# Ids of the first one-hot table loaded first, residues amid the masks, no filling matmuls, and one last block of 64 samples

## The chip, the cores and the metric

One core of a Trainium2 chip runs the kernel. The metric is the device time of one execution in microseconds, as the median of several runs. The engines are TensorE (PE, its weight loads PEld), VectorE (DVE), ScalarE (ACT), GpSimd (POOL) and SyncE (SP), which issues most loads.

## The reference

For 512 samples, 26 embedding rows of 128 float32 values are looked up in 26 tables (1,000 to 125,000 rows), a dense row is added as the 27th feature, all 351 pairwise dot products of the 27 are taken, and with the dense row they go through a small network:

```python
e = jnp.stack([tbl_0[ids[:, 0]], ..., tbl_25[ids[:, 25]]], axis=1)   # 512 x 26 x 128
combined = jnp.concatenate([e, r_dense_x[:, None, :]], axis=1)
z = jnp.einsum('bfd,bgd->bfg', combined, combined)[:, TRIU_I, TRIU_J]  # 351 pairs
h = jnp.concatenate([z, r_dense_x], axis=1)                          # 479
h = jnp.maximum(h @ W_top1 + b_top1, 0.0)                            # 512
h = jnp.maximum(h @ W_top2 + b_top2, 0.0)                            # 256
y = h @ W_top3
```

## The kernel before

**One-hot tables.** Ten small tables (8 or 10 chunks of 128 rows each, 86 chunks in all) are not gathered but multiplied by masks. SP broadcasts a table's ids to all partitions (`hot_raw`, 256 KB) and loads the table (`tab`, 512 or 640 KB). ScalarE shifts the ids (`shift`, L366) and cuts the table to a high part (`high`, L377, two halves `h`). VectorE makes a mask of 128x512 for each chunk (`make_mask`, L312) and the residue `low` = table minus high (`make_low`, L321), once for each half. In `one_hot` TensorE multiplies each chunk's high part (L449) and low part (L453) with its mask, adding up in PSUM; two chunks are one piece, 43 pieces in all. ScalarE copies a finished table to `emb` (L381). The three buffers of `hot_raw` and `tab` and the 14 of `mask` are rings: SP waits for shifts and residues of three tables before.

**Gathered tables.** GpSimd gathers the other 16 tables with 64 indirect transfers (L288), 128 rows each, eight samples. They go in 18 steps: 15 of four gathers, one of two, and two of one. For each step TensorE transposes the rows (L464), ScalarE copies them to `emb` (L386), TensorE forms the dot products (`interact`: L480 for steps 0 to 7, pairs of samples; L486 for the rest), and VectorE merges them (L327, L329). The interactions need all one-hot tables.

**Network.** Samples are taken in blocks: 128, 128, 128, 64, 32, 32. For a block, VectorE and ScalarE spread the merged products to `z` (L223, two of four sample positions each, four copies for a position), TensorE runs layer 1 (L505, 64 matmuls), both engines apply the relu (L337, L394), TensorE runs layer 2 (L523), ScalarE writes `h2` (L405), TensorE runs layer 3 (L531), ScalarE copies `y` (L413), and at the end SP stores it (L272).

**Order.** `jobs()` lists the jobs of TensorE, VectorE and ScalarE with assumed durations, needs and earliest starts, and `plan()` writes out each engine's order: always the job that can start first, and of equals the one with the longest chain behind it. Where TensorE would wait long, it puts in `fill`: blank matmuls. In this kernel that is 12 at the start and 5 before layer 1 of block 2. Ahead of all stand 12 warming matmuls (L544). TensorE's order ends: ... layer 2 of block 2, transposes 14 and 15, layer 1 of block 3, interactions 14 and 15, transposes 16 and 17, layer 3 of 2, layer 2 of 3, interactions 16 and 17, layer 1 of 4, layer 3 of 3, layer 1 of 5, layer 2 of 4 and 5, layer 3 of 4 and 5. Transpose 6 stands behind piece 39 and transpose 7 behind piece 42, the last.

**At the start** SP issues the gather ids, then ids and tables; ScalarE's queue has one load, the first half of table 0. VectorE clears a blank tile and the padding of `emb` (L295), prepares the gather ids (L298, L301), and casts the row numbers (L303), which the first shift needs. Behind the tables SP loads x, the pattern of the merge, x again by rows, and the weights (L260 to L269).

Of the kernel before, what the change touches and what calls it, by code (L numbers as in the profile page):

```python
# [12 lines left out]
P = 128  # L13
# [26 lines left out]
PAIRED_STEPS = 8  # L40
# [17 lines left out]
WARM = 12  # L58
# [22 lines left out]

PAIRED_GROUPS = step_groups(PAIRED_STEPS).start

# [22 lines left out]
def tower(nc, table, gather_ids, hot_tables, hot_ids, x_t, x_rows, second, w1, w2, b2, w3, out):  # L106
    with ExitStack() as ctx:
# [28 lines left out]
        merged_pairs = sb("merged_pairs", [P, PAIRED_GROUPS, PAIR, MERGED], F32)  # L136
        merged = sb("merged", [P, B // GROUP - PAIRED_GROUPS, MERGED], F32)
# [18 lines left out]
        tab_half_in = sem("tab_half_in")  # L156
# [36 lines left out]
        def step_columns(k, first, end):  # L193

            count = len(step_groups(k))
            if k < PAIRED_STEPS:
                both = p_z[:, k % Z_RING, 0:count * PAIR * SLOTS].rearrange("p (g s c) -> p g s c", g=count, s=PAIR)
                return both[:, :, :, first:end]
            return p_z[:, k % Z_RING, 0:count * SLOTS].rearrange("p (g c) -> p g c", g=count)[:, :, first:end]

        def step_merged(k, end):

            if k < PAIRED_STEPS:
                return merged_pairs[:, step_groups(k).start:step_groups(k).stop, :, 0:end]
            return merged[:, step_groups(k).start - PAIRED_GROUPS:step_groups(k).stop - PAIRED_GROUPS, 0:end]

        def step_second(k):

            if k < PAIRED_STEPS:
                return second_sb[:, 0:len(step_groups(k))]  # L210
            return second_sb[:, 0:len(step_groups(k)), 0]

        def copy_to_z(copy, n, s, signal):

            first, end = BLOCK_AT[n] // GROUP, BLOCK_AT[n + 1] // GROUP
            if end <= PAIRED_GROUPS:
                source = merged_pairs[32 * s:32 * s + SLOTS, first:end, s % PAIR]
            else:
                source = merged[32 * s:32 * s + SLOTS, first - PAIRED_GROUPS:end - PAIRED_GROUPS]
# [73 lines left out]
        def _(dve):  # L293
            nc.vector.memset(blank[:], 0.0).then_inc(blank_ready, 1)
            nc.vector.memset(emb[:, :, SLOTS:PAD], 0.0).then_inc(pad_ready, 1)  # L295
# [6 lines left out]
            dve.wait_ge(iota_done, len(SIZES))  # L302
            nc.vector.tensor_copy(chunk_row[:], chunk_row_i[:]).then_inc(chunk_row_ready, 1)  # L303
            def make_mask(e, h):

                if h == 0:
                    dve.wait_ge(hot_ids_ready, e + 1)
                for c in range(h * HC[e] // 2, (h + 1) * HC[e] // 2):
# [46 lines left out]
        def _(act):  # L355
            act.dma_start(tab[:, 0, half(0, 0)], hot_tables[0][:, half(0, 0)]).then_inc(tab_in[0], 16)
# [12 lines left out]
            def cut_high(e, h):  # L369
# [5 lines left out]
                if e == 0 and h == 1:  # L375
                    act.wait_ge(tab_half_in, 16)
# [61 lines left out]
        def _(pe):  # L438
            def one_hot(i):

                for m in range(i * HOT_PIECE, (i + 1) * HOT_PIECE):
                    e, c = CHUNKS[m]
                    slot = e % TABLE_RING
# [5 lines left out]
                    nc.tensor.matmul(p_1[:, e % 2, :], high[:, slot, c * D:(c + 1) * D], mask[:, m % MASK_RING, :],  # L449
                                     start=(c == 0), stop=False)  # L450
                    if c in (0, HC[e] // 2):
                        pe.wait_ge(low_ready, 2 * e + 1 + (c > 0))
                    last = nc.tensor.matmul(p_1[:, e % 2, :], low[:, slot, c * D:(c + 1) * D], mask[:, m % MASK_RING, :],  # L453
                                            start=False, stop=(c == HC[e] - 1))
                    last.then_inc(chunk_done, 1)
# [11 lines left out]
            def interact(k):  # L467
# [7 lines left out]
                if k < PAIRED_STEPS:  # L475
# [59 lines left out]
            def fill(k, n):  # L535

                if k >= Z_RING:
                    pe.wait_ge(second_merged, min(k - Z_RING + 1, STEPS))
                for i in range(n):
                    nc.tensor.matmul(p_z[:, k % Z_RING, :], blank[:, 0:P], blank[:], start=True, stop=True)  # L540

# [3 lines left out]
            for what, *i in PE_ORDER:  # L545
# [12 lines left out]
                if what == "fill":  # L558
                    fill(*i)
# [17 lines left out]
def jobs():  # L577
# [8 lines left out]
    for e in range(NH):  # L586
        job(act, 0.72, [("residue", e - TABLE_RING, 1)], "shift", e, at=IDS_AT + IDS_STEP * e)
        for h in range(2):
# [3 lines left out]
            job(dve, 0.52 * n, [("shift", e), ("high", e, h), ("hot", (FIRST_CHUNK[e] + (h + 1) * n - MASK_RING - 1) // HOT_PIECE)], "residue", e, h, at=IDS_AT)  # L592
# [5 lines left out]
    for k in range(STEPS):  # L598
        n = len(step_gathers(k))
        job(pe, 0.125 * n, [("t_copy", k - T_RING)], "transpose", k, at=landing(STEP_AT[k + 1]), count=2 * n)  # L600
        job(act, 0.17 + 0.11 * n, [("transpose", k)], "t_copy", k)
        paired = k < PAIRED_STEPS
        job(pe, (0.24 if paired else 0.14) * n, [("t_copy", k), ("hot_copy", NH - 1), ("x_copy",), ("merge", k - Z_RING)], "interact", k, count=(16 if paired else 32) * n)
        job(dve, 0.22 + (0.145 if paired else 0.1) * n, [("interact", k)], "merge", k)
    for n in range(BLOCKS):
# [4 lines left out]
        for s in HIGH_QUADRANTS:  # L610
            job(act, 0.76 + 0.007 * size, merges, "spread_act", n, s)
        job(pe, LAYER_TIME[size, TILES1[n]], [("spread", n, LOW_QUADRANTS[-1]), ("spread_act", n, HIGH_QUADRANTS[-1]),
            ("layer1_low", n - L_RING), ("layer1_high", n - L_RING), ("interact", STEPS - 1) if n == BLOCKS - 2 else ("hot_copy", NH - 1)], "layer1", n, count=64 * TILES1[n])
        job(dve, 0.15 + 0.0042 * size, [("layer1", n), ("layer2", n - L_RING)], "layer1_low", n)
        job(act, 0.18 + 0.0034 * size, [("layer1", n), ("layer2", n - L_RING)], "layer1_high", n)
        job(pe, LAYER_TIME[size, TILES2[n]] / 2, [("layer1_low", n), ("layer1_high", n), ("layer3", n - 1) if n < BLOCKS - 1 else ("t_copy", STEPS - T_RING), ("y_out", y_of(n) - 1) if n < BLOCKS - 1 else None], "layer2", n, count=32 * TILES2[n])
        job(act, 0.36 + 0.0018 * size, [("layer2", n), ("layer3", n - L_RING)], "layer2_out", n)
        job(pe, 0.2, [("layer2_out", n)], "layer3", n, count=8)
    for i in range(len(Y_AT) - 1):
        job(act, 0.38, [("layer3", last_block_of_y(i))], "y_out", i)  # L620
# [3 lines left out]
def plan(fill_least=4, fill_time=0.225):  # L624
# [16 lines left out]
    free = {"PE": 6.3, "DVE": 4.5, "ACT": 5.0}  # L641
    end = {}
    order = {"PE": [], "DVE": [], "ACT": []}
    inter, fetched = 0, FETCH_AHEAD
    while len(end) < len(todo):
        best = None
        for key, (engine, time, _, at, _) in todo.items():
            if key in end or any(n not in end for n in needs[key]):
                continue
            start = max([at, free[engine]] + [end[n] + (HANDOVER if todo[n][0] != engine else 0) for n in needs[key]])  # L650
# [6 lines left out]
        if engine == "PE" and gap > fill_least * fill_time + 0.3:  # L657
            if inter < Z_RING or ("merge", inter - Z_RING) in end and end["merge", inter - Z_RING] <= free[engine]:
                order["PE"].append((free["PE"], ("fill", inter, int((gap - 0.3) / fill_time))))
# [6 lines left out]
        if key[0] == "interact":  # L666
            inter = key[1] + 1
# [68 lines left out]
```

## Time and profile before

| | |
|---|---|
| median of 3 runs | 108.7 us (108.56 to 109.25) |
| the profiled execution | 108.99 us |
| its span, first to last instruction | 107.1 us |
| TensorE / VectorE / ScalarE / GpSimd busy | 99.9 / 72.3 / 62.7 / 66.0 us |
| granted TensorE clock, mean | 1.000 |
| moved by DMA | 14.96 MB |

The busy time of TensorE overlaps itself, since matmuls are pipelined. A wait is told by the idle time ahead of an instruction and what ended it. The 1.89 us between span and time lie around the instructions.

### The profile page before, as it was taken

What the parts mean: (1) busy time and instruction counts of PE and PEld (TensorE: products, weight loads), DVE (VectorE), ACT (ScalarE), POOL (GpSimd) and SP (SyncE); (2) the same over time, 40 slices, a digit from 0 to 9 for tenths busy, and PEclk for the clock granted to TensorE, in tenths of its full rate; (3) what the DMA queues carried; (4) which work ended last, traced back from release to release, by engine and by line L of the source; (5) the groups of instructions that cost most, each with busy time, mean ns of one, the idle gap of its engine ahead of it and who ended that gap; (6) DMA issues with size and microseconds to landing.
All of it is one profiled execution on the core that took longest, in us unless ns stands there. A gap on an engine that the chain in (4) does not pass through costs nothing.

```text
span 107.1 us, 3912 instructions
## 1 busy us (share of the span) xinstructions
PE 99.9 (93%) x1665; PEld 80.4 (75%) x1665; DVE 72.3 (68%) x201; ACT 62.7 (59%) x130; POOL 66.0 (62%) x72
## 2 busy tenths in 40 slices
PE   5999999999999999997979999999999998958991
PEld 2346688888788768875869988998887987937890
DVE  4659999999999999997008999712291057185410
ACT  5067796887969784812250686634278059629623
POOL 3277777777777788777777777777777772000000
PEclk9999999999999999999999999999999999999999
DMA  2799788578789767999322122122212121000000
GB/s 51 224 329 403 210 259 304 141 286 293 171 321 291 188 254 214 151 254 345 100 63 55 51 55 54 51 63 66 55 49 55 49 58 49 6 0 6 6 6 1
DMA packets 6187, 14.96 MB, mean 140 GB/s; under 512 B 1893, under 2 KB 2021, under 8 KB 6027
## 3 DMA queue, kind: packets, MB, share of 16 engines
q1 hardware_dynamic: 3978, 10.25, 29.4%
q0 software_dynamic: 2048, 4.20, 15.9%
q8 instruction: 13, 0.21, 0.8%
q10 hardware_dynamic: 144, 0.26, 0.7%
q14 instruction: 4, 0.03, 0.1%
HBM read 14.70 MB, written 0.00 MB: 137 GB/s over the span
## 4 chain that ended last, share of the span: by engine, by line
PE 46%; POOL 27%; issue 11%; DMA 8%; ACT 4%; DVE 3%; ACTq 0%
POOL gathered L288 27%; PE p L505 16%; DMA gathered<-in_table,row_ids 8%; PE p_z L480 7%; PE p L523 6%; PE p_z L486 6%; PE p_t L464 5%; DVE emb L295 2%; ACT z L223 2%; PE p L453 1%; PE p L449 1%; PE p L531 1%; PE p_z L540 1%; ACT emb L381 1%; PE p_t L523 1%
## 5 line engine op out<-in xcount | busy, mean ns | idle before, releaser
L288 POOL DMA_INDIRECT gathered<-in_table,row_ids x64 | 65.1, 1018 | 22.2 <-issue 18.6
L449 PE MATMUL p<-mask,high 128*128 128x512 f32 x86 | 34.5, 401 | 0.0
L453 PE MATMUL p<-mask,low 128*128 128x512 f32 x86 | 34.2, 397 | 0.1
L312 DVE TENSOR_SCALAR mask<-hot_shifted 128x512 fp32r<-128x512 f32 x86 | 32.2, 435 | 2.2 <-ACT hot_shifted L366 2.2
L453 PEld LDWEIGHTS p<-mask,low 128*128 128x128 f32 x86 | 16.2, 188 | 4.9 <-DVE low L321 1.6
L449 PEld LDWEIGHTS p<-mask,high 128*128 128x128 f32 x86 | 16.2, 188 | 3.0
L505 PE MATMUL p<-z,w_sb 128*64 128x128 f32 (+2 forms) x384 | 17.4, 248 | 1.1 <-issue 0.6
L505 PEld LDWEIGHTS p<-z,w_sb 128*64 128x64 f32 x384 | 16.4, 137 | 2.1 <-issue 1.5
L381 ACT COPY emb<-p 128x512 f32<-128x512 f32 x10 | 11.3, 1126 | 7.6 <-PE p L453 7.6
L377 ACT CAST high<-tab 128x512 fp32r<-128x512 f32 (+1 forms) x20 | 12.1, 651 | 5.1 <-DMA tab<-in_hot_table 5.1
L321 DVE TENSOR_TENSOR low<-tab,high 128x512 fp32r<-128x512 f32 (+1 forms) x20 | 14.4, 718 | 0.0
L337 DVE TENSOR_SCALAR h<-p 64x512 f32<-64x512 f32 (+2 forms) x6 | 3.0, 505 | 14.3 <-PE p L505 14.3
L386 ACT COPY emb<-p_t 128x512 f32<-128x512 f32 (+2 forms) x18 | 9.4, 535 | 4.7 <-PE p_t L464 4.5
L464 PE MATMUL p_t<-identity,gathered 128*128 128x128 f32 x64 | 10.2, 281 | 0.9 <-DMA gathered<-in_table,row_ids 0.9
L223 ACT COPY z<-merged 27x32 f32<-27x32 f32 (+3 forms) x32 | 9.2, 288 | 2.3 <-DVE merged L329 1.9
L464 PEld LDWEIGHTS p_t<-identity,gathered 128*128 128x128 f32 x64 | 7.1, 140 | 3.7 <-DMA gathered<-in_table,row_ids 1.5
L223 ACT COPY z<-merged_pairs 27x128 f32<-27x128 f32 (+1 forms) x16 | 6.3, 394 | 5.5 <-DVE merged_pairs L329 5.3
L366 ACT ACTIVATE hot_shifted<-hot_raw,chunk_row 128x512 f32<-128x512 int32 x10 | 7.2, 721 | 3.6 <-DMA hot_raw<-in_hot_ids 3.6
L480 PE MATMUL p_z<-emb 128*64 128x54 f32 x256 | 7.9, 223 | 0.7 <-ACT emb L381 0.7
L480 PEld LDWEIGHTS p_z<-emb 128*64 128x64 f32 x256 | 7.6, 138 | 1.1 <-ACT emb L381 0.9
L523 PE MATMUL p<-h,w_sb 128*64 128x128 f32 (+2 forms) x160 | 8.2, 255 | 0.0
L394 ACT ACTIVATE h<-p 64x512 f32<-64x512 f32 (+2 forms) x6 | 2.7, 450 | 9.3 <-PE p L505 9.3
(38 smaller groups left out, 72.4 us busy)
## 6 DMA issues: line engine op xcount, KB each, us to landing
tab<-in_hot_table SPq DMA_DIRECT2D x6, 512.0 KB, 4.0
hot_raw<-in_hot_ids SPq DMA_DIRECT2D x10, 256.0 KB, 5.2
tab<-in_hot_table SPq DMA_DIRECT2D x3, 640.0 KB, 4.2
gathered<-in_table,row_ids POOLq DMA_INDIRECT x64, 3.3
w_sb<-in_w SPq DMA_DIRECT2D x1, 1024.0 KB
w_sb<-in_w SPq DMA_DIRECT2D x1, 512.0 KB
tab<-in_hot_table ACTq DMA_DIRECT2D x1, 256.0 KB, 3.0
tab<-in_hot_table SPq DMA_DIRECT2D x1, 256.0 KB, 4.9
```

Source lines behind the costliest of these rows:

```text
L223: last = copy(dst[:, :, :, s], source[:, :, j * CQ:j * CQ + columns(j)])
L288: nc.gpsimd.indirect_dma_start(gathered[:, g % G_RING, :], None, table, bass.IndirectOffsetOnAxis(row_ids[:, g:g + 1], 0)).then_inc(gather ...
L312: nc.vector.tensor_scalar(mask[:, m % MASK_RING, :], hot_shifted[:, e % TABLE_RING, :], float(-c), None, ALU.is_equal).then_inc(mask_ready, 1)
L321: nc.vector.tensor_tensor(low[:, slot, half(e, h)], tab[:, slot, half(e, h)], high[:, slot, half(e, h)], ALU.subtract).then_inc(low_ready, 1)
L377: nc.scalar.copy(high[:, e % TABLE_RING, half(e, h)], tab[:, e % TABLE_RING, half(e, h)]).then_inc(high_ready, 1)
L381: nc.scalar.copy(emb[:, :, NG + e], p_1[:, e % 2, :]).then_inc(hot_copied, 1)
L449: nc.tensor.matmul(p_1[:, e % 2, :], high[:, slot, c * D:(c + 1) * D], mask[:, m % MASK_RING, :], start=(c == 0), stop=False)
L453: last = nc.tensor.matmul(p_1[:, e % 2, :], low[:, slot, c * D:(c + 1) * D], mask[:, m % MASK_RING, :], start=False, stop=(c == HC[e] - 1))
L464: last = nc.tensor.transpose(p_t[:, k % T_RING, i * P:(i + 1) * P], gathered[:, g % G_RING, :], identity[:])
L480: last = nc.tensor.matmul(p_z[64 * half:64 * half + 64, k % Z_RING, i * w:(i + 1) * w], emb[:, first:first + PAIR, :], emb[:, first:first ...
L505: last = nc.tensor.matmul(l1_columns(n, c, c + 1)[i:i + rows, 0], w1_sb[:, t, c * P + i:c * P + i + rows], z[:, t, BLOCK_AT[n]:BLOCK_AT[n ...
L523: last = nc.tensor.matmul(l2_columns(n, m)[i:i + rows], w2_sb[:, c, m * P + i:m * P + i + rows], h1[:, n % L_RING, c, 0:block_samples(n)], ...
```

## The change

1. Ids of table 0 are issued by ScalarE's queue, first, ahead of the first half of table 0; SP has the second half of table 0 right behind the gather ids. Table 1 is loaded in two halves (its first half under `tab_in[1]`, the second under `tab_half_in[1]`).
2. VectorE casts the row numbers ahead of clearing the padding and preparing the gather ids.
3. In table 0's first half VectorE makes two masks, the residue, then the other two masks; in its second half the residue comes ahead of the four masks. In the other tables nothing changes.
4. A piece on TensorE is high, high, low, low in place of high, low, high, low.
5. `fill` is gone, and 9 warming matmuls stand in place of 12.
6. The last two blocks of 32 samples become one of 64: five blocks in place of six; the third part of `y` has 64 columns; layer 2 of the last block is in 2 column tiles in place of 4. Layer 1 of the last block but one no longer waits for the last interaction.
7. The planner's assumed durations and starts are other numbers. Steps 0 to 7 stay in pairs; the new helper `single_group` changes no address in this form.

```diff
-BLOCK_AT = [0, 128, 256, 384, B - 2 * PAD, B - PAD, B]
+BLOCK_AT = [0, 128, 256, 384, B - 2 * PAD, B]
-Y_AT = [0, 256, B - PAD, B]
+Y_AT = [0, 256, B - 2 * PAD, B]
-TILES2 = [2] * (BLOCKS - 1) + [4]
+TILES2 = [2] * BLOCKS
-WARM = 12
+WARM = 9
+TABLES_IN_HALVES = 2
...
             for e in range(NH):
+                if e == 0:
+                    sp.dma_start(tab[:, 0, half(0, 1)], hot_tables[0][:, half(0, 1)]).then_inc(tab_half_in[0], 16)
+                    continue
                 if e >= TABLE_RING:
                     sp.wait_ge(hot_ids_ready, e - TABLE_RING + 1)
                 sp.dma_start(hot_raw[:, e % TABLE_RING, :], hot_ids[:, e, :]).then_inc(hot_ids_in[e], 16)
-                if e == 0:
-                    sp.dma_start(tab[:, 0, half(0, 1)], hot_tables[0][:, half(0, 1)]).then_inc(tab_half_in, 16)
+                if e < TABLES_IN_HALVES:
+                    sp.dma_start(tab[:, e, half(e, 0)], hot_tables[e][:, half(e, 0)]).then_inc(tab_in[e], 16)
+                    sp.dma_start(tab[:, e, half(e, 1)], hot_tables[e][:, half(e, 1)]).then_inc(tab_half_in[e], 16)
                     continue
...
             nc.vector.memset(blank[:], 0.0).then_inc(blank_ready, 1)
+            dve.wait_ge(iota_done, len(SIZES))
+            nc.vector.tensor_copy(chunk_row[:], chunk_row_i[:]).then_inc(chunk_row_ready, 1)
             nc.vector.memset(emb[:, :, SLOTS:PAD], 0.0).then_inc(pad_ready, 1)
...
-                    make_mask(*i)
-                    make_low(*i)
+                    e, h = i
+                    first, end = h * HC[e] // 2, (h + 1) * HC[e] // 2
+                    ahead = end if e > 0 else 2 if h == 0 else first
+                    make_masks(e, first, ahead)
+                    make_low(e, h)
+                    make_masks(e, ahead, end)
...
+            act.dma_start(hot_raw[:, 0, :], hot_ids[:, 0, :]).then_inc(hot_ids_in[0], 16)
             act.dma_start(tab[:, 0, half(0, 0)], hot_tables[0][:, half(0, 0)]).then_inc(tab_in[0], 16)
...
-TABLE_AT, TABLE_STEP, IDS_AT, IDS_STEP = 6.0, 3.2, 5.6, 2.5
-GATHER_AT, GATHER_STEP, GATHER_STEP_HOT, GATHER_LANDS = 4.4, 1.26, 1.42, 3.0
+TABLE_AT, TABLE_STEP, IDS_AT, IDS_STEP = 4.6, 2.8, 3.95, 2.2
+GATHER_AT, GATHER_STEP, GATHER_STEP_HOT, GATHER_LANDS = 4.8, 1.245, 1.385, 2.7
-HANDOVER = 0.15
+HANDOVER = 0.13
+HOT_EARLY, HOT_EARLY_FIRST = 0.45, {0: 0.9, 1: 0.1, 2: 0.85, 3: 0.0}
-LAYER_TIME = {(128, 2): 3.5, (64, 2): 2.3, (32, 2): 2.3, (32, 4): 1.1}
+LAYER1_TIME = {(128, 2): 3.68, (96, 2): 2.9, (64, 2): 2.1, (32, 2): 2.07, (32, 4): 1.1, (64, 4): 2.1}
+LAYER2_TIME = {(128, 2): 1.95, (96, 2): 1.5, (64, 2): 1.15, (32, 2): 1.13, (32, 4): 0.76}
...
-    free = {"PE": 6.3, "DVE": 4.5, "ACT": 5.0}
+    free = {"PE": 5.1, "DVE": 4.5, "ACT": 3.9}
```

## Rows read from the trace of the kernel before

**Rows 1.** The page, part 1: busy time, share of the span, instructions.

```profile
PE 99.9 (93%) x1665; PEld 80.4 (75%) x1665; DVE 72.3 (68%) x201; ACT 62.7 (59%) x130; POOL 66.0 (62%) x72
```

**Rows 2.** A stretch: length, busy PE, PEld, DVE, ACT, POOL, clock, DMA share, GB/s.

```profile
6.65:50.16 43.51, 42.69 (x195) 32.59 (x193) 43.51 (x106) 31.27 (x45) 34.06 (x32) 1.00 0.84 258
```

**Rows 3.** Timeline of 0 to 9 us: start, length, engine, line, what, [idle before].

```profile
0.74 0.39 ACTq L356 DMA_DIRECT2D tab<-in_hot_table  x1
1.17 0.42 SPq L252 DMA_DIRECT2D hot_raw<-in_hot_ids  x1
1.19 5.10 PE L544 MATMUL p<-blank 128*128 128x512 bf16 x12 [1.19 <-DVE blank L294]
1.62 2.19 DVE L295 MEMSET emb<- 128x2560 f32 x1 [0.48 <-issue]
4.30 0.17 DVE L303 CAST chunk_row<-chunk_row_i 128x20 f32<-128x20 int32 x1
5.89 0.72 ACT L366 ACTIVATE hot_shifted<-hot_raw,chunk_row 128x512 f32<-128x512 int32 x1 [3.23 <-DMA hot_raw<-in_hot_ids]
6.12 2.75 PE L540 MATMUL p_z<-blank 128*128 128x512 bf16 x12
6.65 1.62 DVE L312 TENSOR_SCALAR mask<-hot_shifted 128x512 fp32r<-128x512 f32 x4 [2.18 <-ACT hot_shifted L366]
8.19 0.68 DVE L321 TENSOR_TENSOR low<-tab,high 128x512 fp32r<-128x512 f32 x1
8.95 0.47 PE L453 MATMUL p<-mask,low 128*128 128x512 f32 x1
```

**Rows 4.** Timeline of 39 to 54 us, and its one row of the chain of waits (start, us, what).

```profile
39.52 0.33 SPq L260 DMA_DIRECT2D x_sb<-in_x_t  x1
41.76 8.52 DMA gathered<-in_table,row_ids
50.31 0.66 PE L464 MATMUL p_t<-identity,gathered 128*128 128x128 f32 x4 [0.68 <-DMA gathered<-in_table,row_ids]
53.75 1.02 ACT L381 COPY emb<-p 128x512 f32<-128x512 f32 x1 [2.15 <-PE p L453]
```

**Rows 5.** Timeline of 66 to 88 us.

```profile
80.45 1.24 PE L540 MATMUL p_z<-blank 128*128 128x512 bf16 x5
```

**Rows 6.** Timeline of the tail, 88 to 107.1 us.

```profile
88.47 2.40 ACT L223 COPY z<-merged 27x64 f32<-27x64 f32 x8 [1.02 <-DVE merged L329]
90.97 2.09 PE L505 MATMUL p<-z,w_sb 128*64 128x64 f32 x64 [0.38 <-issue]
93.16 0.42 DVE L337 TENSOR_SCALAR h<-p 64x256 f32<-64x256 f32 x1 [2.79 <-PE p L505]
95.01 0.32 PE L486 MATMUL p_z<-emb 128*32 128x27 f32 x14 [1.07 <-issue]
95.26 0.44 PE L464 MATMUL p_t<-identity,gathered 128*128 128x128 f32 x2
96.15 1.15 PE L523 MATMUL p<-h,w_sb 128*64 128x64 f32 x32
98.17 0.19 DVE L329 COPY_PREDICATED merged<-second_sb,p_z 128x26 f32<-128x26 int32 x1
98.18 2.06 PE L505 MATMUL p<-z,w_sb 128*64 128x32 f32 x64 [0.49 <-ACT z L223]
98.65 1.99 ACT L223 COPY z<-merged 27x32 f32<-27x32 f32 x8
102.91 0.28 DVE L337 TENSOR_SCALAR h<-p 64x128 f32<-64x128 f32 x1 [2.27 <-PE p L505]
```

**Rows 7.** DMA issues of 0 to 1.5 us: line, count, KB, us to landing.

```profile
tab<-in_hot_table ACTq DMA_DIRECT2D x1, 256.0 KB, 3.0
hot_raw<-in_hot_ids SPq DMA_DIRECT2D x1, 256.0 KB, 4.6
```

**Rows 8.** The gathers' own view: transfers from issue to landing, us.

```profile
DMA to landing us min/median/max: 2.4/3.3/8.5
```

More of the change, by code:

```diff
@@ L39 @@
 PAIR = 2
-PAIRED_STEPS = 8
+PAIRED = range(0, 8)
 HALF = SLOTS // 2
@@ L79, with single_group @@
 GROUPS_MAX = max(len(step_groups(k)) for k in range(STEPS))
-PAIRED_GROUPS = step_groups(PAIRED_STEPS).start
+PAIRED_GROUPS = range(step_groups(PAIRED.start).start, step_groups(PAIRED.stop).start)
+def single_group(g):
+    return g if g < PAIRED_GROUPS.start else g - len(PAIRED_GROUPS)
 def steps_for(samples):
@@ L155, in tower @@
         tab_in = [sem(f"tab_in{e}") for e in range(NH)]
-        tab_half_in = sem("tab_half_in")
+        tab_half_in = [sem(f"tab_half_in{e}") for e in range(TABLES_IN_HALVES)]
         x_in = sem("x_in")
@@ L201, in step_merged @@
         def step_merged(k, end):
-            if k < PAIRED_STEPS:
-                return merged_pairs[:, step_groups(k).start:step_groups(k).stop, :, 0:end]
-            return merged[:, step_groups(k).start - PAIRED_GROUPS:step_groups(k).stop - PAIRED_GROUPS, 0:end]
+            if k in PAIRED:
+                first = step_groups(k).start - PAIRED_GROUPS.start
+                return merged_pairs[:, first:first + len(step_groups(k)), :, 0:end]
+            first = single_group(step_groups(k).start)
+            return merged[:, first:first + len(step_groups(k)), 0:end]
         def step_second(k):
-            if k < PAIRED_STEPS:
+            if k in PAIRED:
                 return second_sb[:, 0:len(step_groups(k))]
@@ L215, in copy_to_z @@
             first, end = BLOCK_AT[n] // GROUP, BLOCK_AT[n + 1] // GROUP
-            if end <= PAIRED_GROUPS:
-                source = merged_pairs[32 * s:32 * s + SLOTS, first:end, s % PAIR]
+            if first in PAIRED_GROUPS:
+                source = merged_pairs[32 * s:32 * s + SLOTS, first - PAIRED_GROUPS.start:end - PAIRED_GROUPS.start, s % PAIR]
             else:
-                source = merged[32 * s:32 * s + SLOTS, first - PAIRED_GROUPS:end - PAIRED_GROUPS]
+                source = merged[32 * s:32 * s + SLOTS, single_group(first):single_group(first) + end - first]
             for j in range(4):
@@ L301, in _, with make_masks @@
             nc.vector.tensor_scalar(row_ids[:], ids_clamped[:], ids_raw[:, NGATHER + 1:NGATHER + 2], None, ALU.add).then_inc(ids_ready, 1)
[L302 to L306, printed above, removed]
+            def make_masks(e, first, end):
+                if first == 0:
                     dve.wait_ge(hot_ids_ready, e + 1)
-                for c in range(h * HC[e] // 2, (h + 1) * HC[e] // 2):
+                for c in range(first, end):
                     m = FIRST_CHUNK[e] + c
@@ L374, in cut_high @@
                         act.wait_ge(chunk_done, FIRST_CHUNK[e - TABLE_RING + 1])
-                if e == 0 and h == 1:
-                    act.wait_ge(tab_half_in, 16)
+                if e < TABLES_IN_HALVES and h == 1:
+                    act.wait_ge(tab_half_in[e], 16)
                 nc.scalar.copy(high[:, e % TABLE_RING, half(e, h)], tab[:, e % TABLE_RING, half(e, h)]).then_inc(high_ready, 1)
@@ L439, in one_hot @@
             def one_hot(i):
-                for m in range(i * HOT_PIECE, (i + 1) * HOT_PIECE):
+                chunks = range(i * HOT_PIECE, (i + 1) * HOT_PIECE)
+                for m in chunks:
                     e, c = CHUNKS[m]
-                    slot = e % TABLE_RING
                     if c == 0 and e >= 2:
@@ L448, in one_hot @@
                     pe.wait_ge(mask_ready, m + 1)
-                    nc.tensor.matmul(p_1[:, e % 2, :], high[:, slot, c * D:(c + 1) * D], mask[:, m % MASK_RING, :],
+                    nc.tensor.matmul(p_1[:, e % 2, :], high[:, e % TABLE_RING, c * D:(c + 1) * D], mask[:, m % MASK_RING, :],
                                      start=(c == 0), stop=False)
+                for m in chunks:
+                    e, c = CHUNKS[m]
                     if c in (0, HC[e] // 2):
                         pe.wait_ge(low_ready, 2 * e + 1 + (c > 0))
-                    last = nc.tensor.matmul(p_1[:, e % 2, :], low[:, slot, c * D:(c + 1) * D], mask[:, m % MASK_RING, :],
-                                            start=False, stop=(c == HC[e] - 1))
-                    last.then_inc(chunk_done, 1)
+                    nc.tensor.matmul(p_1[:, e % 2, :], low[:, e % TABLE_RING, c * D:(c + 1) * D], mask[:, m % MASK_RING, :],
+                                     start=False, stop=(c == HC[e] - 1)).then_inc(chunk_done, 1)
             def transpose(k):
@@ L533, in layer3 @@
                 last.then_inc(l3_done, 1)
[L535 to L540, printed above, removed]
             pe.wait_ge(blank_ready, 1)
@@ L591, in jobs @@
                 "high", e, h, at=TABLE_AT + TABLE_STEP * e)
-            job(dve, 0.52 * n, [("shift", e), ("high", e, h), ("hot", (FIRST_CHUNK[e] + (h + 1) * n - MASK_RING - 1) // HOT_PIECE)], "residue", e, h, at=IDS_AT)
+            job(dve, 0.52 * n, [("shift", e), ("high", e, h) if e else None, ("hot", (FIRST_CHUNK[e] + (h + 1) * n - MASK_RING - 1) // HOT_PIECE)], "residue", e, h, at=4.8)
         job(act, 1.11, [("hot", FIRST_CHUNK[e + 1] // HOT_PIECE - 1)], "hot_copy", e)
@@ L599, in jobs @@
         n = len(step_gathers(k))
-        job(pe, 0.125 * n, [("t_copy", k - T_RING)], "transpose", k, at=landing(STEP_AT[k + 1]), count=2 * n)
+        job(pe, 0.15 * n, [("t_copy", k - T_RING)], "transpose", k, at=landing(STEP_AT[k + 1]), count=2 * n)
         job(act, 0.17 + 0.11 * n, [("transpose", k)], "t_copy", k)
-        paired = k < PAIRED_STEPS
-        job(pe, (0.24 if paired else 0.14) * n, [("t_copy", k), ("hot_copy", NH - 1), ("x_copy",), ("merge", k - Z_RING)], "interact", k, count=(16 if paired else 32) * n)
-        job(dve, 0.22 + (0.145 if paired else 0.1) * n, [("interact", k)], "merge", k)
+        paired = k in PAIRED
+        job(pe, (0.24 if paired else 0.16) * n, [("t_copy", k), ("hot_copy", NH - 1), ("x_copy",), ("merge", k - Z_RING)], "interact", k, count=(16 if paired else 32) * n)
+        job(dve, 0.22 + (0.16 if paired else 0.105) * n, [("interact", k)], "merge", k)
     for n in range(BLOCKS):
@@ L649, in plan @@
                 continue
-            start = max([at, free[engine]] + [end[n] + (HANDOVER if todo[n][0] != engine else 0) for n in needs[key]])
+            sooner = early(key[1]) if key[0] == "hot" else 0
+            start = max([at, free[engine]] + [end[n] + (HANDOVER if todo[n][0] != engine else 0) -
+                                              (sooner if n[0] == "residue" else 0) for n in needs[key]])
             this = (max(start, free[engine]), -remaining(key), key)
@@ L656, in plan @@
         gap = start - free[engine]
-        if engine == "PE" and gap > fill_least * fill_time + 0.3:
-            if inter < Z_RING or ("merge", inter - Z_RING) in end and end["merge", inter - Z_RING] <= free[engine]:
-                order["PE"].append((free["PE"], ("fill", inter, int((gap - 0.3) / fill_time))))
         if engine == "PE":
```

30 lines of the change are left out of this document (14 added, 16 removed).

## The prediction

> **What bounds the kernel now.** I read the page first: TensorE is busy 99.9 of 107.1 us [rows 1], so the question is which of its few waits are real, and whether anything else keeps pace with it. Two stretches matter by the table of stretches: from 6.65 to 50.16 us VectorE is busy 43.51 of 43.51 us, with ScalarE at 31 us [rows 2]. So in the one-hot phase VectorE (masks and residues) never rests, and TensorE runs just behind it: 42.69 busy in the same stretch. The timeline of the start shows what holds the phase back. VectorE's first mask starts at 6.65, after the shift of ids at 5.89, which waited 3.23 us for the ids' transfer; the first residue starts at 8.19, and TensorE, filled with blank matmuls until then, does its first residue matmul at 8.95 [rows 3]. At the phase's other end the chain of waits and the timeline agree on one thing: transpose step 6 starts at 50.31 after 0.68 us of waiting for a gather that was issued at 41.76 and took 8.52 us, then come the last three one-hot pieces and the copy at 53.75 [rows 4]. From there TensorE is the bound up to the tail, with about one microsecond of waiting for the copies of block 2, filled by 5 blank matmuls at 80.45 [rows 5]. Then comes the tail, 90.97 to 107.1, in which TensorE, ScalarE and VectorE take turns [rows 6].
>
> **First ids first.** The ids of table 0 were SP's second transfer, issued at 1.17 and landed 4.6 us later; the one that ScalarE's queue had first, issued at 0.74 with the same 256 KB, landed in 3.0 us [rows 3, 7]. The change gives the ids that place. Their cost lies between 3.0 us (place) and 4.6 us (kind: 128 copies of one row); I take 3.3, nearer to the row with the same place and size. Landing is then 0.74 + 3.3 = 4.04, the shift takes 0.72 and VectorE starts 0.04 later: 4.80 in place of 6.65, **1.85 us earlier**. The ends give 4.55 (not 4.50: VectorE is free only then) and 6.1, so 2.1 and 0.55 us. What is moved: the first half of table 0 becomes ScalarE's second transfer, issued some 0.4 us later (0.39 a piece), and if it takes the 4.6 us of a second place it lands at 5.8; its cast of 0.6 then ends at 6.4 where the residue, after two masks of 0.4, could start at 5.6. That would give back up to 0.8 us, and is inside the lower end. SP's second half of table 0 comes one place sooner; table 1 in two halves adds one SP issue of 0.43 us ahead of later loads, hidden because residue 1.0 comes four microseconds after. ScalarE's table load slips by 0.4, hidden by the 3.23 us of waiting ahead of its first shift.
>
> **Two masks, then the residue.** The number of masks and residues is the same, so VectorE's 43.5 us are unchanged; only the first residue comes two masks (0.8 us) sooner after the first mask. With masks at 4.80 it ends at 4.8 + 0.8 + 0.68 = 6.3, in place of 8.87. TensorE's pairs in the order high, high, low, low are the same four matmuls. TensorE is ahead of need here, because VectorE's pace decides.
>
> **The cast of row numbers ahead of the clearing.** 0.17 us and a hand-over go in front of the 2.19 us clearing, behind which the gather ids wait [rows 3]; all 64 gathers start 0.2 us later. TensorE meets the gathers late (it takes the last at 95.26 [rows 6], and waits for none after 50.31; a landing takes 2.4 to 8.5 us, 3.3 in the median [rows 8]), so 0.2 costs nothing, unless TensorE gains more than it does here; then it is 0.2.
>
> **No filling.** The 12 fillers ran until 8.5 in time now given to real matmuls; the 5 at 80.45 stood in a wait. Price nothing, cover: the wait itself. What they may also have held is the clock: 12 warming matmuls of 512 columns took 5.10 us, 0.43 each, up to 6.1 us, and the next 12 only 2.75, 0.23 each [rows 3]: the first at 1.2 GHz, the others at 2.4 GHz. I take it that the real matmuls, at 0.23 apart, keep it as the fillers did; the other case is a rival below. The Trainium skill (TensorE: Matmul & The Clock Gate, Part 1: The HAM clock gate) has the throttled clock as the default, which sustained activity releases, and this speaks against fewer matmuls at the start; the rise near 6.1 agrees with it, and by it the time would be the 107.8 of that rival in place of 106.7.
>
> **How much of the 1.85 reaches the end of the phase.** The gate there is the gather of step 6. SP's bulk loads start at 39.52 [rows 4], behind the last table, whose issue waits for a residue. They therefore move with VectorE. The landing at 50.28 lies in their backlog. I take it that the landing moves with them, less the 0.2 of the later gather at the worst: 48.5. I followed the new planner through this phase, for the order alone: transpose 6 stays behind piece 39, steps 0, 4 and 5 move two to five pieces later, which no one waits for. TensorE was there at 50.31 - 0.68 = 49.6 and is now at 47.8, waits, and ends the phase **1.8 us earlier**. Bounds: 0 if the landing stays, 1.85 if all moves. The Trainium skill (DMA: Bandwidth & Descriptors, Queues, rings and completion order) has each engine alternate between the queues that have work; the 8.52 us of this gather against a median of 3.3 agree, and by it the delay follows the bulk packets.
>
> **The middle** is TensorE's own work; since after 50.31 it waits for no gather, so 1.8 is carried to layer 1 of block 3: 90.97 becomes 89.2.
>
> **The last block.** Removed: one layer 1 of 32 samples (2.06), whose 64 matmuls cost the same for 64 samples (2.09), and one layer 2. But the removed layer 1 (98.18 to 100.24) ran beside the last copies to z (98.65 to 100.64), so it gives nothing [rows 6]. After the last merge (98.36) the path was 8.74 us. Now: ScalarE's 8 copies of 27x64 take 2.40 where the old ones ended 2.28 after the merge (+0.12); layer 1 +0.03; its output 0.42 for 0.28 (+0.14); layer 2 1.15, against 1.23 from its input's end at 103.19 to 104.42 with the wait for the other block's (-0.08); h2, layer 3 and y together +0.16, since their rows of 64 samples are 0.05, 0.10 and about 0.01 longer than those of 32. Together **+0.37**. Ahead of the merge stands a stop of 1.07 us in the midst of step 15, put down to issue and not to a semaphore [rows 6]. It depends on where the instruction stream stands; there are fewer instructions and another order. Between 0 and 1.07 no row is nearer to either end: I take half, **-0.55**.
>
> **Sum.** 107.1 - 1.8 - 0.55 + 0.37 = 105.1 span; the profiled execution was 108.99, 1.89 around the span: 107.0. It stands 0.29 above the median of 108.7, so **106.7 us**.
>
> **Rivals.**
> *Steps 16 and 17 come ahead of layer 2 of block 3.* Now they start some 2.0 us after their transposes (95.26), behind layer 3 and layer 2 (96.15 to 97.30) [rows 6]. By the new planner's figures their inputs and TensorE's free moment fall within 0.1 us of each other, so the order can tip. Then some 0.6 for the copy of the transposes stays in place of 2.0: 106.7 - 1.4 = 105.3. Chance 0.20.
> *The clock rises later.* Now 9 warm until 5.0 and TensorE then waits for masks until 5.3 to 5.6. If the low level lasts for as long again as it did (4.9 us), a pair of matmuls takes 0.85 against VectorE's pace of 0.5 and 2.0 us of lag build up, of which 0.7 to 0.9 vanish in the wait at 47.8: +1.1, so 107.8. For it speaks the gap; against it that a slow TensorE would be fully busy and that the gap is short. Chance 0.12.
> *Step 6's gather does not move*, because the DMA backlog ends when it did. Then the phase ends as before: 106.7 + 1.8 = 108.5. Chance 0.10. For it speaks only that one landing is all the trace has.
> *The stop of issue stays whole*: 106.7 + 0.5 = 107.2. Chance 0.10.
> *Slower than before:* the landing stays near 50.5 and the planner, told of earlier landings than the trace shows, puts transpose 6 two pieces sooner, before piece 38. TensorE waits there, and then five pieces of 0.93 follow: 50.5 + 0.42 + 4.65 = 55.6 against 53.7. That is 1.8 later where the sum has 1.8 earlier: 110.3. It decides from a landing after about 50.0 on. Chance 0.06.
> The forecast itself 0.42.
>
> **Range and chances.** 105.0 to 108.5: the low end holds the other order, the high one the late clock and the unmoved gather. One per cent is 1.1 us (a measurement of this kernel tells about that from no change): faster, below 107.6, is the forecast, the other order, most of the whole stop, and part of the late clock: 0.72. Within: 0.21. Slower, above 109.8: 0.07.
>
> **What would show it.** First mask near 4.8; first residue matmul near 6.4 with matmuls 0.23 apart soon after; the wait of transpose 6 ending near 48.5; last one-hot matmul near 51.9; layer 1 of block 3 near 89.2; no stop of 1 us among the interactions after it; 9.1 us from the last merge to the end. A first mask after 5.5, matmuls 0.43 apart beyond 7 us, or transpose 6 after 50 would make it wrong.

## The result and the profile after

The changed kernel takes 110.32 us in the median of 4 runs (109.22 to 110.79), the kernel before 108.78 (4 runs). The ratio is 1.0113, with a 95% interval of 1.0065 to 1.016: about 1.2 us slower. 106.7 us in a range of 105.0 to 108.5 had been forecast, so the forecast missed in size and in sign. The profiled execution took 110.79 us, the longest of the four; its span is 108.9 us. Executions that took over 1.5% more than the fastest of their kernel are left out of all medians and ratios below, which bears on e4 (five of ten) and e7 (two of ten).

The page of the changed kernel, parts 1 and 2 (slices of 2.7 us):

```profile
PE 95.6 (88%) x1513; PEld 78.8 (72%) x1513; DVE 70.6 (65%) x192; ACT 60.8 (56%) x119; POOL 66.0 (61%) x72
...
PE   5939999999999999995989997999997997981971
...
PEclk9995899999999999999999999999999999999587
```

TensorE does 4.3 us less (before: [rows 1]), and yet the span is 1.8 us longer. In two places the granted clock is below full: in the slices near 9 to 12 us and in the last three.

The start, as timeline rows and then as DMA issues of 0 to 1.5 us (KB, us to landing), which answer to [rows 3, 7]:

```profile
5.15 0.72 ACT L386 ACTIVATE hot_shifted<-hot_raw,chunk_row 128x512 f32<-128x512 int32 x1 [2.00 <-DMA hot_raw<-in_hot_ids]
5.30 1.15 POOL L302 DMA_INDIRECT gathered<-in_table,row_ids  x1 [3.65 <-DVE row_ids L317]
5.90 0.77 DVE L327 TENSOR_SCALAR mask<-hot_shifted 128x512 fp32r<-128x512 f32 x2 [0.89 <-ACT hot_shifted L386]
7.12 0.69 DVE L336 TENSOR_TENSOR low<-tab,high 128x512 fp32r<-128x512 f32 x1 [0.44 <-ACT high L397]
7.13 0.73 PE L469 MATMUL p<-mask,high 128*128 128x512 f32 x2 [1.92 <-ACT high L397]
...
48.86 0.81 DVE L336 TENSOR_TENSOR low<-tab,high 128x640 fp32r<-128x640 f32 x1
```

```profile
hot_raw<-in_hot_ids ACTq DMA_DIRECT2D x1, 256.0 KB, 4.3
tab<-in_hot_table ACTq DMA_DIRECT2D x1, 256.0 KB, 5.3
...
ids_raw<-in_gather_ids SPq DMA_DIRECT2D x1, 33.0 KB, 3.7
```

The ids took 4.3 us in the first place, not 3.3, and the first mask starts at 5.90, 0.75 us sooner than before. The first half of table 0, now second, took 5.3 us: VectorE waits for its cast to the high part in the midst of the masks (0.44), and its last residue starts at 48.86 against 49.35, 0.49 sooner. The gather ids took 3.7 us in place of 2.7, and GpSimd starts at 5.30 in place of 4.67, 0.63 later.

The end of the one-hot phase, as timeline rows and one row of the chain of waits (start, us, what), which answer to [rows 4]:

```profile
39.03 0.33 SPq L274 DMA_DIRECT2D x_sb<-in_x_t  x1
...
42.67 7.71 DMA gathered<-in_table,row_ids
...
50.43 0.66 PE L485 MATMUL p_t<-identity,gathered 128*128 128x128 f32 x4 [1.32 <-DMA gathered<-in_table,row_ids]
53.86 1.02 ACT L401 COPY emb<-p 128x512 f32<-128x512 f32 x1 [2.15 <-PE p L475]
```

The bulk loads start 0.49 sooner, but the gather that transpose 6 needs is issued 0.91 later and lands at 50.38, where it landed at 50.28 before. TensorE waits 1.32 us for it in place of 0.68, and the phase ends at 53.8, as in the kernel before (53.7).

One stretch of the start and two of the tail (columns as in [rows 2]), and timeline rows of the tail that answer to [rows 6]:

```profile
8.50:11.80 3.30, 3.30 (x10) 2.60 (x9) 3.30 (x10) 2.24 (x5) 2.52 (x3) 0.50 1.00 341
98.50:100.70 2.20, 0.01 (x1) 0.02 (x1) 1.40 (x7) 2.08 (x9) 0.00 (x0) 0.99 0.00 0
100.70:104.30 3.60, 3.59 (x64) 3.46 (x64) 0.00 (x0) 0.24 (x1) 0.00 (x0) 0.53 0.02 5
```

```profile
92.07 2.08 PE L526 MATMUL p<-z,w_sb 128*64 128x64 f32 x64 [0.75 <-DVE z L233]
94.09 1.06 PE L507 MATMUL p_z<-emb 128*32 128x27 f32 x96
...
96.30 1.15 PE L544 MATMUL p<-h,w_sb 128*64 128x64 f32 x32
...
98.00 0.19 DVE L344 COPY_PREDICATED merged<-second_sb,p_z 128x26 f32<-128x26 int32 x1
...
100.71 3.59 PE L526 MATMUL p<-z,w_sb 128*64 128x64 f32 x64 [2.20 <-DVE z L233]
```

Layer 1 of the last block has the same 64 matmuls as that of block 3, and takes 3.59 us where that takes 2.08. Its granted clock is 0.53 of full, that is 1.2 GHz for nearly all of it, after 2.2 us in which TensorE did nothing. At the start the stretch from 8.50 to 11.80 stands at 0.50; the wait of 1.92 us ahead of the first one-hot matmul (7.13) is the only one behind the warming matmuls. The fall does not come each time: the profiled execution of e9 below has a wait of 1.55 us there and keeps its matmuls 0.23 apart. The stop of 1.07 us ahead of the last merge is gone (96 interaction matmuls in 1.06 us).

Where the 1.8 us of span came from, place by place:

| | before | after | change so far |
|---|---|---|---|
| first interaction | 54.82 | 54.92 | +0.10 |
| layer 1 of block 0 | 65.58 | 66.39 | +0.81 |
| layer 1 of block 2 | 81.64 | 82.47 | +0.83 |
| layer 1 of block 3 | 90.97 | 92.07 | +1.10 |
| last merge done | 98.36 | 98.19 | -0.17 |
| end of the span | 107.1 | 108.9 | +1.8 |

From the last merge to the end it is 10.71 us against 8.74: +1.97, of which 1.5 is the slow layer 1. What is left, 0.47, is near the 0.37 that had been added up for the wider block.

### The profile page after: what moved, and what is told of

Same layout as the page of the kernel before. It is cut to its first block, busy times and chain, and to the rows that moved or that the text cites. A ratio compares the mean times of both kernels' runs of the same rounds, so it can differ in the third digit from the quotient of the medians.

```text
span 108.9 us, 3582 instructions
## 1 busy us (share of the span) xinstructions
PE 95.6 (88%) x1513; PEld 78.8 (72%) x1513; DVE 70.6 (65%) x192; ACT 60.8 (56%) x119; POOL 66.0 (61%) x72
## 4 chain that ended last, share of the span: by engine, by line
PE 40%; POOL 27%; issue 11%; DMA 10%; DVE 8%; ACT 2%; DVEq 0%; ACTq 0%
POOL gathered L302 27%; PE p L526 15%; PE p_z L501 7%; DMA gathered<-in_table,row_ids 7%; PE p_z L507 6%; DVE z L233 5%; PE p_t L485 4%; DMA ids_raw<-in_gather_ids 3%; PE p L544 3%; PE p L475 1%; PE p L469 1%; PE p_t L544 1%; PE p L552 1%; ACT emb L401 1%; DVE merged L344 1%
## 5 line engine op out<-in xcount | busy, mean ns | idle before, releaser
L469 PE MATMUL p<-mask,high 128*128 128x512 f32 x86 | 28.2, 411 | 1.9 <-ACT high L397 1.9
L475 PE MATMUL p<-mask,low 128*128 128x512 f32 x86 | 28.1, 407 | 0.1
L526 PE MATMUL p<-z,w_sb 128*64 128x128 f32 (+1 forms) x320 | 16.8, 272 | 4.0 <-DVE z L233 4.0
L352 DVE TENSOR_SCALAR h<-p 64x512 f32<-64x512 f32 (+1 forms) x5 | 2.9, 577 | 16.9 <-PE p L526 16.9
L233 ACT COPY z<-merged 27x64 f32<-27x64 f32 (+2 forms) x24 | 7.7, 321 | 2.6 <-DVE merged L344 2.3
L414 ACT ACTIVATE h<-p 64x512 f32<-64x512 f32 (+1 forms) x5 | 2.5, 506 | 11.5 <-PE p L526 11.5
L507 PE MATMUL p_z<-emb 128*32 128x27 f32 x512 | 7.1, 195 | 0.6 <-issue 0.6
```

Source lines behind the costliest of these rows:

```text
L469: nc.tensor.matmul(p_1[:, e % 2, :], high[:, e % TABLE_RING, c * D:(c + 1) * D], mask[:, m % MASK_RING, :], start=(c == 0), stop=False)
L475: nc.tensor.matmul(p_1[:, e % 2, :], low[:, e % TABLE_RING, c * D:(c + 1) * D], mask[:, m % MASK_RING, :], start=False, stop=(c == HC[e] - ...
L507: last = nc.tensor.matmul(p_z[PAD * s:PAD * s + PAD, k % Z_RING, i * SLOTS:(i + 1) * SLOTS], emb[:, g * GROUP + s, :], emb[:, g * GROUP + ...
L526: last = nc.tensor.matmul(l1_columns(n, c, c + 1)[i:i + rows, 0], w1_sb[:, t, c * P + i:c * P + i + rows], z[:, t, BLOCK_AT[n]:BLOCK_AT[n ...
```

## The experiments

All ratios are to the kernel before, timed beside each run. The theory was at first: (A) the emptied wait ahead of the last layer 1 let the clock fall, and (A1) the gather of step 6 sets the end of the one-hot phase whatever the start does. The rivals: (B) that the slow layer 1 has another cause, and (A2) that the slow stretch at 9 to 12 us is what costs.

| run | kernel | median, us | ratio, 95% interval |
|---|---|---|---|
| e1 | after, fillers in the tail | 108.46 | 0.9944 (0.9901 to 0.9987) |
| e2 | after, 14 warming matmuls | 109.90 | 1.0117 (1.0046 to 1.0189) |
| e3 | both | 108.62 | 0.9972 (0.9938 to 1.0005) |
| e4 | both, weights after step 6's gathers | 109.64 | 1.0099 (1.0049 to 1.0148) |
| e5 | before, no fillers | 108.68 | 0.9941 (0.9902 to 0.9979) |
| e6 | before, last block of 64 | 106.40 | 0.9724 (0.9655 to 0.9793) |
| e7 | before, weights after step 6's gathers | 109.92 | 1.0050 (1.0004 to 1.0096) |
| e8 | after, two blocks of 32, 14 warming | 109.29 | 0.9987 (0.9946 to 1.0028) |
| e9 | after, one planner's need put back | 106.63 | 0.9744 (0.9684 to 0.9805) |
| e10 | e6 without that need | 109.33 | 1.0025 (0.9985 to 1.0066) |
| e11 | e6, weights after step 7's gathers | 106.28 | 0.9712 (0.9654 to 0.9771) |
| e12 | e9, 14 warming, weights after step 7's | 105.51 | 0.9632 (0.9574 to 0.9689) |

### The clock: e1, e2, e3

```diff
                 if what == "layer1":
+                    if i[0] == BLOCKS - 1:
+                        pe.wait_ge(second_merged, STEPS - 2)
+                        for _ in range(10):
+                            nc.tensor.matmul(p_z[:, STEPS % Z_RING, :], blank[:, 0:P], blank[:], start=True, stop=True)
                     layer1(*i)
```

(e1; e2 has `WARM = 14` in place of 9, e3 has both.)

> The changed kernel, with 10 blank matmuls of 512 columns ahead of layer 1 of the last block, in the 2.2 us in which TensorE waits for the last copies to z. Theory A (the emptied wait let the clock fall): the clock stays at 2.4 GHz, that layer 1 takes 2.1 us in place of 3.6, time 108.8 in place of 110.3. Rival B (layer 1 is slow for its own reasons, the clock is only seen with it): layer 1 stays at 3.6, time 110.3, or 0.1 more for the fillers.

> The changed kernel with 14 warming matmuls in place of 9, so that TensorE is busy until the first one-hot matmul near 7.1. Theory A1 (the gap of 1.9 us let the clock fall at 8.4, but the gather of step 6 sets the end of the one-hot phase): no stretch at 1.2 GHz before 12 us, the wait at transpose 6 grows, the last one-hot matmul stays near 53.8, time within 0.3 of the changed kernel's 110.3. Rival A2 (the slow stretch itself delays the phase): the last one-hot matmul comes 1 us sooner, time 109.3.

> The changed kernel with both: 14 warming matmuls and 10 blank ones ahead of the last layer 1. Theory A with A1: clock 1.000 throughout, time as with the tail's fillers alone, 108.7, so equal to the kernel before. With A2: 107.7.

The timeline of e1 in the tail:

```profile
96.96 2.39 ACT L233 COPY z<-merged 27x64 f32<-27x64 f32 x8 [0.15 <-DVE merged L344]
...
97.40 2.11 PE L570 MATMUL p_z<-blank 128*128 128x512 bf16 x9 [0.16 <-issue]
...
99.45 2.09 PE L526 MATMUL p<-z,w_sb 128*64 128x64 f32 x64
```

The same layer 1 takes 2.09 us behind matmuls that compute nothing (9 of the 10 are recorded). Against 1.0113 for the changed kernel 0.9944 is 1.8 us less. That is theory A, and rival B is out. By contrast e2 kept the clock up at the start and gave nothing that can be told from none (1.0117 against 1.0113, and the interval of e2 reaches 0.8 us to either side), and e3 is not below e1. In the profiled execution of e1 the start was even slower than in the changed kernel:

```profile
7.97 1.05 PE L475 MATMUL p<-mask,low 128*128 128x512 f32 x2
...
12.24 0.99 PE L469 MATMUL p<-mask,high 128*128 128x512 f32 x2
13.07 0.63 PE L475 MATMUL p<-mask,low 128*128 128x512 f32 x2
...
50.11 0.66 PE L485 MATMUL p_t<-identity,gathered 128*128 128x128 f32 x4 [0.87 <-DMA gathered<-in_table,row_ids]
```

The matmuls stand 0.43 us apart up to 13.0, and TensorE still waits 0.87 us for the gather at 50.11. The first interaction starts at 54.92 and 54.61 behind the slow starts of the changed kernel and e1, and at 54.30 and 54.94 behind the fast ones of e2 and e3. A slow start is swallowed in the wait for the gather, so A1 holds and A2 is out.

### The start alone, and the fillers alone: e8, e5

e8 is the changed kernel with `BLOCK_AT`, `Y_AT` and `TILES2` of the kernel before and `WARM = 14`; e5 is the kernel before without fillers:

```diff
-                order["PE"].append((free["PE"], ("fill", inter, int((gap - 0.3) / fill_time))))
+                pass
```

> The changed kernel with the two last blocks of 32 back, and 14 warming matmuls: the new start and order of pieces alone, with the clock kept up. Theory A1: the one-hot phase ends near 53.8 as before, the tail is that of the kernel before: 108.8 within 0.5. Rival (the new start gains): 107.3 or less.

> The kernel before with its fillers left out (the 12 at the start and the 5 ahead of layer 1 of block 2), all else as it was. Theory A: TensorE idles from 6.3 to about 8, the clock falls in a stretch after it or does not rise; a stretch of 1.2 GHz in the one-hot phase costs up to 1 us where transpose 6 has 0.7 of wait to give, so 108.8 to 109.8. Rival (fillers do nothing): 108.8, clock 1.000.

The new start and its order of pieces, with the changed planner, give nothing: 0.9987, with the last one-hot work and the first interaction (54.62) where they were. Leaving out the fillers alone costs nothing either, it even gives some 0.6 us (0.9941), though in the timeline of e5 the matmuls stand 0.43 us apart from 8.9 to 12.3 us, as in the changed kernel, and the expectation had the time equal or up. Where the 0.6 comes from was not sought. So neither the new start nor the missing fillers are the loss.

### The block of 64: e6, e9, e10

e6 puts one last block of 64 into the kernel before. Its planner has a line that the change removed, and e9 puts that line back into the changed kernel, e10 takes it out of e6:

```diff
         job(pe, LAYER1_TIME[size, TILES1[n]], [("spread", n, LOW_QUADRANTS[-1]), ("spread_act", n, HIGH_QUADRANTS[-1]),
-            ("layer1_low", n - L_RING), ("layer1_high", n - L_RING), ("hot_copy", NH - 1)], "layer1", n, count=64 * TILES1[n])
+            ("layer1_low", n - L_RING), ("layer1_high", n - L_RING), ("interact", STEPS - 1) if n == BLOCKS - 2 else ("hot_copy", NH - 1)], "layer1", n, count=64 * TILES1[n])
```

> The kernel before with one last block of 64 samples in place of two of 32 and nothing else; its planner still may fill, and it puts layer 1 of block 3 behind the last interactions, beside the last copies to z. Theory A: that layer 1 keeps TensorE busy in the last wait, the clock stays at 2.4 GHz, and the sum of terms gives +0.4 less what the order saves (layers 1 to 3 of block 3 no longer ahead of the last interactions, 2 to 3 us): 106 to 107.5. Rival (the order puts block 3's layers on the path instead): 109 or more.

> The changed kernel with one line of its planner put back: layer 1 of the block before the last needs the last interaction again. TensorE's order then ends with interactions 14 to 17, layer 1 of blocks 3 and 4, layer 2 of 3 and 4, layer 3 of 3 and 4. Theory E (that line is where the merged block's gain went: layer 1 of block 3 stood ahead of the last interactions, and nothing was left for the wait of 2.2 us): the last merge comes near 96.5 in place of 98.2, layer 1 of block 3 runs in the wait, the clock stays up, time 106.5 in place of 110.3. Rival (the start is what costs): 109 or more.

> The kernel before with one last block of 64 samples, as in the run that took 106.4, but without that need: layer 1 of block 3 goes ahead of interaction 14, and the planner itself puts 10 blank matmuls ahead of the last layer 1. Theory E: last merge near 98.2, clock up, 0.4 us more than the kernel before for the wider last block: 108.8 to 109.3, which is 2.5 above the other order. Rival (the merged block gains by itself): 106.5.

With five blocks the last but one is block 3. The line makes its layer 1 wait in the order for interaction 17. (With the six blocks of the kernel before it bears on block 4, so that kernel, too, has layer 1 of block 3 ahead of the last interactions.) The timeline of e9:

```profile
92.13 1.05 PE L507 MATMUL p_z<-emb 128*32 128x27 f32 x96 [1.09 <-ACT emb L406]
...
94.68 0.33 PE L507 MATMUL p_z<-emb 128*32 128x27 f32 x16 [0.19 <-ACT emb L406]
95.02 2.40 PE L526 MATMUL p<-z,w_sb 128*64 128x64 f32 x64
...
98.01 2.08 PE L526 MATMUL p<-z,w_sb 128*64 128x64 f32 x64 [0.58 <-issue]
```

The last interaction is done near 95.0 instead of 97.7, since 2.1 us of layer 1 and 1.1 of layer 2 no longer stand ahead of it. And layer 1 of block 3 (95.02 to 97.42) fills the wait for the last copies and keeps the clock up, so the layer 1 behind it takes 2.08. One line of the order is worth some 4.0 us here (1.0113 to 0.9744). e10 shows it from the other side: without the line, even with 10 fillers that its planner put in by itself and the last layer 1 at full speed (2.09 us), the block of 64 is worth nothing (1.0025), and with it 3.0 us (e6, 0.9724). Since the fillers keep the clock up in e10, the 3.3 us between the two are the order's own. They are a gain that the changed kernel missed, not a loss against the kernel before, which has the same order there.

### The gate at transpose 6: e7, e4, e11, e12

```diff
+            sp.wait_ge(gather_in[6], 16 * len(step_gathers(6)))
             sp.dma_start(w1_sb[:], w1).then_inc(dense_in, 16)
```

(e7 and e4; e11 and e12 wait for `gather_in[7]`.)

> The kernel before, SP waiting for the gathers of step 6 before it issues the weights. Theory D: the 0.7 us of wait at transpose 6 is gone, time 108.1. Rival: the same 108.8, as VectorE's last residue at 50.2 holds the last pieces anyway.

> The same with both fills, and SP waits for the gathers of step 6 before it issues w1, w2, w3 and b2. Theory D (the bulk loads hold back the gather that transpose 6 waits for, 7 to 8 us in place of 3.6): that gather lands some 4 us sooner, the wait of 1.3 us at transpose 6 is gone, the last one-hot matmul comes near 52.5, time 1.3 below the run with both fills: 107.4. Rival (the gather is slow behind x and its rows, or the weights are late for layer 1 of block 0): no change or slower.

e7 missed its 108.1: it took 109.9 us, 1.0050 of the kernel before. Its timeline:

```profile
50.15 0.60 PE L465 MATMUL p_t<-identity,gathered 128*128 128x128 f32 x4
...
54.47 0.66 PE L465 MATMUL p_t<-identity,gathered 128*128 128x128 f32 x4 [0.98 <-DMA gathered<-in_table,row_ids]
```

The timeline of e4:

```profile
48.75 0.60 PE L486 MATMUL p_t<-identity,gathered 128*128 128x128 f32 x4
...
54.68 0.66 PE L486 MATMUL p_t<-identity,gathered 128*128 128x128 f32 x4 [2.56 <-DMA gathered<-in_table,row_ids]
```

Transpose 6 comes without a wait in both, at 50.15 and 48.75. Its last gather took 5.8 us in e7 and 4.4 in e4, against 7.4 to 8.5 in the ten kernels that load the weights beside it. So the weights did hold that gather back. But issued from 48.08 (e7) and 46.88 (e4) on they met the gathers of step 7 instead, and TensorE waits 0.98 and 2.56 us there. The expectation of 107.4 for e4 missed as well, at 109.6. The collision has to be moved past step 7:

> The kernel before with one last block of 64 samples, and SP waits for the gathers of step 7 before it issues the weights, so that neither transpose 6 nor transpose 7 meets the bulk loads. Theory D2 (the bulk loads set the end of the one-hot phase; waiting for step 6 alone only moved the collision to step 7): no wait for a gather at either, interaction 0 starts near 53.9 in place of 54.5, time 105.7 in place of 106.4. Rival (VectorE's last residue at 50.2 sets it, or the weights land too late for layer 1 of block 0 at 65): 106.4 or more.

> The changed kernel with the need put back, 14 warming matmuls, and the weights issued after the gathers of step 7. Theory: here VectorE ends at 49.5 and TensorE at 51.5 when the gathers come in time, so interaction 0 starts near 53.2 and the gain of the new start shows at last: 105.0, below the run on the kernel before. Rival (gathers start 0.4 us later and step 7's becomes the gate): 106.4, no better than without.

Timeline of e12:

```profile
49.05 0.60 PE L486 MATMUL p_t<-identity,gathered 128*128 128x128 f32 x4
...
52.26 0.60 PE L486 MATMUL p_t<-identity,gathered 128*128 128x128 f32 x4
53.53 4.64 PE L502 MATMUL p_z<-emb 128*64 128x54 f32 x152 [0.67 <-ACT emb L402]
```

Neither transpose waits, and the first interaction starts at 53.53, 1.3 us sooner than in the kernel before. In e11 it starts at 54.08: there VectorE's last residue comes at 49.34, in e12 at 48.98, and the time of e11 is 106.28, 0.1 below e6, not the 0.7 expected. So the new start was worth something once the gathers no longer set the end: at most 0.8 us (e12 against e11), for e12 has also the warming, the other numbers of the planner and no fillers. e12 missed its 105.0 by 0.5 and is the best version: 105.5 us, 0.9632 (0.9574 to 0.9689), below both kernels.

## Why the prediction was wrong, step by step

All three signs of being wrong that it named came: a first mask after 5.5 (5.90), matmuls 0.43 apart beyond 7 us, and transpose 6 after 50 (50.43). Two steps failed that the sum hangs on: that the landing of step 6's gather moves with the bulk loads, and that the removed layer 1 gives nothing and costs nothing.

- **First ids first: missed in size.** The transfer was taken as 3.3 us between bounds of 3.0 and 4.6; it was 4.3, near the bound for the kind (128 copies of one row) and not the one for the place. With the first half of table 0 late as well (5.3 us, which the text had as a possible 0.8 of loss) 0.49 of the 1.85 us was left at VectorE's end.
- **The clearing and the gather ids: missed.** 0.2 us had been counted for the cast. The transfer of the gather ids also took 1.0 us longer, now that three transfers of 256 KB start beside it by 1.2 us in place of two, and GpSimd's start slipped by 0.63. No price was given for what the moved transfers do to their neighbours.
- **How much reaches the end of the phase: the step that failed first.** The landing was to move with the bulk loads, to 48.5; it stayed at 50.38, and the term of -1.8 measured +0.1 at the first interaction. The named rival, the gather that does not move, with a chance of 0.10, came true. The text took the landing as a place in a backlog that moves as the bulk loads do. In the ten kernels that load the weights beside it this gather was issued between 41.60 and 42.75 and the first weights between 41.44 and 42.30, and it landed between 49.8 and 50.4 in all of them, with no clear order by either. What fixes the landing there stays open; that the weights hold it back is shown (e7, e4, e11, e12). And VectorE had gained only 0.49 by then, so that 1.8 could not have come out even with the gather in time.
- **No filling.** The rival had TensorE begin the one-hot work at 1.2 GHz. In the changed kernel it began at full speed and fell back at about 8.4 us for 3.3 us; the price of 1.1 us was too high, since e2 shows none, because the wait at transpose 6 takes it up. The other wait, the one ahead of the last layer 1, was never looked at.
- **The last block: the step that cost the sign.** That the removed layer 1 gives nothing was right on the path and wrong in what followed. It had kept TensorE busy in the wait for the copies. Without it the clock fell, and the layer 1 behind was 3.59 us, not 2.09: the term of +0.37 measured +1.97. With the unmoved gather alone the sum would have come to 108.5, still in the range; with this term too it comes to 110.1.
- **The stop of issue.** -0.55 was taken; at that place it was -1.07, but one of 0.63 us came up among interactions 9 (66.09 in the changed kernel). Its sum is near -0.4. That the stop depends on where the instruction stream stands, as the text said, the traces bear out: with 9 warming matmuls it stands ahead of the last 17 of the 128 matmuls of interaction 9 (changed kernel, e1, e9), with 14 ahead of the last 22 (e3, e8), which is the same matmul counted from the start. What makes it, why it lasts 0.18 us in one and 0.74 in another, and why e2 has none there stays open.
- **The order.** The text saw steps 16 and 17 as what might tip. Interaction 16 did come ahead of layer 2 of block 3 (96.01), interaction 17 stayed behind it (97.38), so the last merge gained nothing by it. The text had the removed need of layer 1 before it in the diff and gave it no price. It carried 3.3 us (e6 against e10) to 4.0 us (e9 against the changed kernel, with the clock in it).

The small delays in the middle (layer 1 of block 0 by 0.8, of block 3 by 0.3 more) are read as the stop of issue and as copies of ScalarE and VectorE that come a little later; this was not tested apart.

The Trainium skill (TensorE: Matmul & The Clock Gate, Part 1: The HAM clock gate) was drawn on for the start: the throttled clock is the default, and activity releases it. The traces agree at both ends, with 0.50 after the wait of 1.92 us at the start and 0.53 behind the 2.2 us without work in the tail, where the blank matmuls of e1 kept it up. But the 107.8 that the prediction tied to the rule did not come: at the start the low clock cost nothing, and where it cost 1.5 us the rule had not been applied.

## What to carry to other kernels

Work that runs in a wait costs nothing on the path, but it may be what keeps TensorE's clock up for what comes next; before it is taken out, ask what runs in that wait afterwards, and put real work there by order before putting in blank matmuls. When an earlier start is to be worth something, follow it to the wait that ends the phase and ask for each input of that wait whether it moves too. In a planned order the removal of one need can be worth more than all the transfers.

## What was not expected of the hardware

- In e1 TensorE's matmuls stayed 0.43 us apart from 1.2 to 13.0 us, with a pause of 1.7 us before 6.95; in the kernel before, busy without a pause, they went to half of that at 6.1. In the stretch 8.20 to 11.80 the table of e1 nevertheless gives a granted clock of 1.00, as the kernel before has 1.000 in the mean although its first 12 matmuls stand 0.43 us apart. So the distance of the matmuls has to be read as well as the granted clock.
- A broadcast of one 2 KB row to 128 partitions took 4.3 us as first transfer of its queue, where a plain load of the same 256 KB in that place took 3.0. Beside it a 33 KB load on another queue took 3.7 us in place of 2.7. How much of either is the broadcast, and how much the third transfer of 256 KB that now starts by 1.2 us, was not tried.
- Twelve kernels, both of the comparison and e1 to e10, all began their first interaction between 54.3 and 55.3 us; only with the weights behind the gathers of step 7 (e11, e12) did it come sooner, at 54.08 and 53.53.
- A stop of TensorE for which the traces show no semaphore keeps its place in the instruction stream: with 5 more matmuls at the start it comes 5 matmuls earlier in interaction 9 (e3 and e8 against the changed kernel, e1 and e9).

The two rows of that stop, first from the timeline of the changed kernel, then from that of e3:

```profile
66.09 0.33 PE L507 MATMUL p_z<-emb 128*32 128x27 f32 x17 [0.63 <-issue]
...
66.00 0.39 PE L507 MATMUL p_z<-emb 128*32 128x27 f32 x22 [0.74 <-issue]
```
